# A recommender tower on one core: the weights' load moved, the stages reordered, and the pairs packed in three K blocks

## What was changed

The load of the pair weights no longer waits for the first Gram half. The stage list is reordered. The pairs are laid out in three blocks of nine Gram columns: each block holds its own triangle, in three copies, and a 9 by 9 square with the next block. `PAIR_ROWS` is 126 before and after. For the last tile, transpose, packing, turn, copy and layer-1 products go block by block, and ScalarE no longer takes part in that packing.

```diff
+BLOCKS = 3
+BLOCK = SLOTS // BLOCKS
+TRIANGLES = [(first, JLOW, first + JLOW - 1) for first in range(0, BLOCK, JLOW)]
+SQUARE_AT = sum(js * kept for _, js, kept in TRIANGLES)
+PAIR_ROWS = SQUARE_AT + BLOCK * BLOCK
...
-    order.append(early.pop(0))
-    order += [("gram", 0, 0), ("gram", 0, 1), *early, ("one_hot", WHOLE), *fills(2, lots[:1]), ("turn", 0)]
-    order += [("gram", 1, 0), *fills(2, lots[1:2]), *layer1(0, 0, 1),
-              ("gram", 1, 1), *layer1(0, 2, 3), *fills(2, lots[2:3]),
-              ("turn", 1), ("layer2", 0, 0), *fills(2, lots[3:]), ("layer2", 0, 1)]
-    order += [("gram", 2, 0), *layer1(1, 0, 1),
-              ("gram", 2, 1), *layer1(1, 2, 3), *fills(3, lots[:1]),
-              ("turn", 2), ("layer2", 1, 0), *fills(3, lots[1:2]), ("layer2", 1, 1),
-              *layer1(2, 0, 1), ("layer3", 0), *fills(3, lots[2:3]), ("gram", 3, 0),
-              *layer1(2, 2), *fills(3, lots[3:4]), *layer1(2, 3), *fills(3, lots[4:])]
-    order += [("gram", 3, 1), ("layer2", 2, 0), ("layer2", 2, 1), ("dense", 3, 0),
-              ("turn", 3), ("dense", 3, 1), ("dense", 3, 2), ("layer3", 1),
-              *layer1(3, 0, 1, 2, 3), ("layer2_both", 3), ("layer3", 2), ("layer3", 3)]
+    order += [("gram", 0, 0), ("one_hot", WHOLE), ("gram", 0, 1), *early,
+              ("gram", 1, 0), ("turn", 0), *layer1(0, 0, 1), ("gram", 1, 1), *layer1(0, 2, 3)]
+    order += [("layer2", 0, 0), ("turn", 1), *fills(2, lots[:1]), ("layer2", 0, 1), *fills(2, lots[1:2]),
+              *layer1(1, 0, 1), ("layer3", 0), *fills(2, lots[2:3]), *layer1(1, 2, 3),
+              *fills(2, lots[3:]), ("gram", 2, 0), ("layer2", 1, 0), ("gram", 2, 1), ("layer2", 1, 1)]
+    order += [("layer3", 1), *fills(3, lots[:1]), ("turn", 2), *layer1(2, 0, 1), *fills(3, lots[1:2]),
+              *layer1(2, 2, 3), ("gram", 3, 0), ("layer2", 2, 0), *fills(3, lots[2:3]), ("layer2", 2, 1),
+              *fills(3, lots[3:4]), ("layer3", 2), *fills(3, lots[4:]), ("gram", 3, 1),
+              *[("dense", 3, m) for m in range(UNIT_BLOCKS1)],
+              ("turn_block", 3, 0), ("turn_block", 3, 1), ("layer1_block", 3, 0), ("turn_block", 3, 2),
+              ("layer1_block", 3, 1), ("layer1_block", 3, 2), ("layer2_both", 3), ("layer3", 3)]
...
             sp.dma_start(w_dense_parts[:], w_dense).then_inc(w_dense_in, 16)
-            sp.wait_ge(gram_done, 1)
             sp.dma_start(w_pairs_sb[:], w_pairs).then_inc(w_pairs_in, 16)
...
+                elif stage == "turn_block":
+                    act.wait_ge(block_done, block + 1)
+                    copy(pairs[:, block, :], pairs_block_bank(block)).then_inc(block_copied, 1)
...
                 elif stage == "gram" and of[1] == 1:
                     dve.wait_ge(gram_done, 2 * of[0] + 2)
-                    nc.vector.transpose(gram[:], ...).then_inc(gram_turned, 1)
-                    for jq in packed_by("dve", of[0]):
-                        last = copy(packed[:, :, PAIR_AT[jq]:PAIR_AT[jq] + KEPT[jq]],
-                                    gram[:, JLOW * jq:JLOW * (jq + 1), 0:KEPT[jq]])
+                    for block in range(BLOCKS):
+                        js = slice(BLOCK * block, BLOCK * (block + 1))
+                        nc.vector.transpose(gram[:, js, :], ...[:, js]).then_inc(block_turned, 1)
+                        for n in range(len(TRIANGLES)):
+                            copy(*triangle(n, slice(block, block + 1)))
+                        copy(*square(block)).then_inc(block_packed, 1)
...
+            def turn_block(t, block):
+                pe.wait_ge(block_packed, block + 1)
...
+                nc.tensor.transpose(pairs_block_bank(block), packed[:, block, :], ident).then_inc(block_done, 1)
+            def layer1_block(t, block):
+                pe.wait_ge(block_copied, block + 1)
+                for m in range(UNIT_BLOCKS1):
+                    product = nc.tensor.matmul(layer1_sums(t, m), w_pairs_sb[:, block, m * P:(m + 1) * P],
+                                               pairs[:, block, :], start=False, stop=(block == BLOCKS - 1))
```

More of the change, by code:

```diff
@@ L69 @@
 JLOW = 3
-JQ = SLOTS // JLOW
 HALF_SAMPLES = SAMPLES_AT_ONCE // 2
-KEPT = [JLOW * (jq + 1) - 1 for jq in range(JQ)]
-PAIR_AT = [sum(KEPT[:jq]) for jq in range(JQ)]
-PAIR_ROWS = sum(KEPT)
+BLOCKS = 3
+BLOCK = SLOTS // BLOCKS
+TRIANGLES = [(first, JLOW, first + JLOW - 1) for first in range(0, BLOCK, JLOW)]
+TRIANGLE_AT = [sum(js * kept for _, js, kept in TRIANGLES[:n]) for n in range(len(TRIANGLES))]
+SQUARE_AT = sum(js * kept for _, js, kept in TRIANGLES)
+PAIR_ROWS = SQUARE_AT + BLOCK * BLOCK
 GATHERS_PER_BANK = 4
@@ L88 @@
 FILL_BANKS = 3
-SPLIT_JQ = 6
 OUTPUTS_AT = HALF_BLOCKS1 * TILE
@@ L101, in pair_rows, with put @@
 def pair_rows():
[L103 to L109, removed]
+    rows = np.full((PAIR_ROWS, BLOCKS), -1)
+    def put(row, block, i, j):
+        a, b = sorted((FEATURE_OF_SLOT[i], FEATURE_OF_SLOT[j]))
+        rows[row, block] = D + a * (FEATURES - 1) - a * (a - 1) // 2 + b - a - 1
+    for block in range(BLOCKS):
+        own, other = BLOCK * block, BLOCK * ((block + 1) % BLOCKS)
+        for (first, js, kept), at in zip(TRIANGLES, TRIANGLE_AT):
+            for j in range(first, first + js):
+                for i in range(j):
+                    put(at + (j - first) * kept + i, block, own + i, own + j)
+        for j in range(BLOCK):
+            for i in range(BLOCK):
+                put(SQUARE_AT + j * BLOCK + i, block, other + i, own + j)
     return rows
@@ L222, in dlrm_tower @@
         columns = sb("columns", [P, BATCH, SLOTS])
[L223 to L226, removed]
+        gram = sb("gram", [P, SLOTS + 1, QUADRANT])
+        packed = sb("packed", [P, BLOCKS, PAIR_ROWS])
+        pairs = sb("pairs", [PAIR_ROWS, BLOCKS, TILE])
+        w_pairs_sb = sb("w_pairs_sb", [PAIR_ROWS, BLOCKS, HIDDEN1])
         w_dense_parts = sb("w_dense_parts", [P, 2, HIDDEN1])
@@ L258, in layer2_sums, with triangle, square, pairs_block_bank @@
             return layer_bank[half][:, 0:TILE]
[L260 to L265, removed]
+        def triangle(n, blocks):
+            first, js, kept = TRIANGLES[n]
+            step = BLOCK * (QUADRANT + 1)
+            own = gram[:].rearrange("p j i -> p (j i)")[:, 0:BLOCKS * step].rearrange("p (b x) -> p b x", x=step)
+            src = own[:, blocks, first * QUADRANT:(first + js) * QUADRANT].rearrange("p b (j i) -> p b j i", i=QUADRANT)
+            dst = packed[:, blocks, TRIANGLE_AT[n]:TRIANGLE_AT[n] + js * kept]
+            return dst.rearrange("p b (j i) -> p b j i", i=kept), src[:, :, :, 0:kept]
+        def square(block):
+            other = BLOCK * ((block + 1) % BLOCKS)
+            return (packed[:, block, SQUARE_AT:].rearrange("p (j i) -> p j i", i=BLOCK),
+                    gram[:, BLOCK * block:BLOCK * (block + 1), other:other + BLOCK])
+        def pairs_block_bank(block):
+            return (pairs_bank, layer_bank[1], pairs_bank)[block][0:PAIR_ROWS, 0:TILE]
         def bank_complete(t, m):
@@ L298, in dlrm_tower @@
         pairs_packed = sem("pairs_packed")
-        packed_by_act = sem("packed_by_act")
+        block_turned = sem("block_turned")
+        block_packed = sem("block_packed")
+        block_done = sem("block_done")
+        block_copied = sem("block_copied")
         pairs_done = sem("pairs_done")
@@ L426, in _ @@
                         split_hi(ahead)
-                elif stage == "gram" and of[1] == 1 and packed_by("act", of[0]):
-                    act.wait_ge(gram_turned, of[0] + 1)
-                    for jq in packed_by("act", of[0]):
-                        last = copy(packed[:, :, PAIR_AT[jq]:PAIR_AT[jq] + KEPT[jq]],
-                                    gram[:, JLOW * jq:JLOW * (jq + 1), 0:KEPT[jq]])
-                    last.then_inc(packed_by_act, 1)
                 elif stage == "turn":
@@ L435, in _ @@
                     copy(pairs[:].rearrange("c j n -> c (j n)"),
-                         pairs_bank[0:PAIR_ROWS, 0:JLOW * TILE]).then_inc(pairs_copied, 1)
+                         pairs_bank[0:PAIR_ROWS, 0:BLOCKS * TILE]).then_inc(pairs_copied, 1)
+                elif stage == "turn_block":
+                    block = of[1]
+                    act.wait_ge(block_done, block + 1)
+                    copy(pairs[:, block, :], pairs_block_bank(block)).then_inc(block_copied, 1)
+                elif stage == "layer1_block" and of[1] == BLOCKS - 1:
+                    for b in range(HALF_BLOCKS1):
+                        act.wait_ge(layer1_done, UNIT_BLOCKS1 * of[0] + b + 1)
+                        nc.scalar.activation(hidden1[:, b, :], layer1_sums(of[0], b), ACT.Relu,
+                                             bias=consts[:, C_B1 + b:C_B1 + b + 1]).then_inc(hidden1_ready[0], 1)
                 elif stage == "layer1" and of[1] < HALF_BLOCKS1:
@@ L495, in _ @@
                         copy(*fill_copy(k)).then_inc(copied["dve"], 1)
+                elif stage == "gram" and of[1] == 1 and of[0] < TILES - 1:
```

(56 more changed lines are left out.)

## The computation

```python
e = jnp.stack([tbl_0[ids[:, 0]], ..., tbl_25[ids[:, 25]]], axis=1)        # 512 x 26 x 128
combined = jnp.concatenate([dense[:, None, :], e], axis=1)                # 512 x 27 x 128
inter = jnp.einsum('bnd,bmd->bnm', combined, combined)
z = jnp.concatenate([dense, inter[:, _TRIU_I, _TRIU_J]], axis=1)          # 128 + 351
h = jnp.concatenate([z, dense], axis=1)                                   # 607
h = jnp.maximum(h @ W_top1 + b_top1, 0.0)                                 # 607 x 512
h = jnp.maximum(h @ W_top2 + b_top2, 0.0)                                 # 512 x 256
y = h @ W_top3                                                            # 256 x 1
```

## Where the time went without the edit

| what | value |
|---|---|
| runs | 108.46 us median (108.01 to 111.59) |
| profiled execution | 107.39 us, span 105.5 us |
| busy share of the span | PE 87%, PEld 73%, GpSimd 63%, VectorE 53%, ScalarE 44% |
| PE busy in 46 to 54, 54 to 62, 62 to 70 us | 6.26, 5.05, 6.87 of 8.00 us |
| PE busy in 70 to 78, 78 to 86 us | 7.59, 7.91 of 8.00 us |
| granted clock in those five stretches | 1.00, 0.89, 0.90, 1.00, 1.00 |
| DMA share in those five stretches | 0.43, 0.71, 0.24, 0.21, 0.24 |

### One profiled run, no edit

One profiled execution on the slowest core, in us unless ns is written; L12 is line 12 of the kernel. 1 busy time (PEld: TensorE's weight loads), 2 busy tenths in 40 slices (PEclk: granted clock), 3 DMA queues, 4 the chain that ended last, 5 costly groups with the idle time before them and its releaser, 6 DMA issues.

```text
span 105.5 us, 3411 instructions
## 1 busy us (share of the span) xinstructions
PE 91.5 (87%) x1483; PEld 76.5 (73%) x1483; DVE 56.0 (53%) x175; ACT 46.6 (44%) x70; POOL 66.4 (63%) x70
## 2 busy tenths in 40 slices
PE   5945999999999899989738196998999999999992
PEld 2304868878768687868638185897898999899991
DVE  4059299999989999899607000044305430125120
ACT  5026476787687886779602140405020504204210
POOL 0778787777777777777877777777777775000000
PEclk9997699999999999999999959999999999999998
DMA  1899999999999999992269622222212122000000
GB/s 42 218 263 228 241 240 235 243 225 224 225 227 230 227 227 212 244 300 87 56 188 250 207 59 58 73 54 51 56 50 56 50 56 62 19 6 0 0 0 1
DMA packets 6110, 14.48 MB, mean 137 GB/s; under 512 B 1872, under 2 KB 2000, under 8 KB 6096
## 3 DMA queue, kind: packets, MB, share of 16 engines
q1 hardware_dynamic: 3984, 9.94, 40.5%
q0 software_dynamic: 2112, 4.33, 16.5%
HBM read 14.26 MB, written 0.00 MB: 135 GB/s over the span
## 4 chain that ended last, share of the span: by engine, by line
PE 37%; POOL 37%; issue 13%; DMA 8%; DVE 2%; ACT 0%
POOL gathered L360 37%; PE gram_banks L577 11%; PE layer_bank L611 7%; DMA gathered<-gathered_tables,gather_ids 7%; PE layer_bank L626 5%; PE fill_bank L555 4%; PE layer_bank L602 3%; PE fill_bank L611 2%; PE pairs_bank L589 2%; DMA gather_ids<-ids_gather 2%; PE gram_banks L626 2%; PE layer_bank L637 2%; DVE gram L499 1%; DVE packed L504 1%; PE fill_bank L602 1%
## 5 line engine op out<-in xcount | busy, mean ns | idle before, releaser
L360 POOL DMA_INDIRECT gathered<-gathered_tables,gather_ids x50 | 51.1, 1022 | 17.3 <-issue 14.9
L542 PE MATMUL fill_bank<-one_hot,table_hi 125*128 125x512 f32 (+1 forms) x80 | 31.3, 413 | 3.7 <-ACT table_hi L405 2.8
L424 ACT COPY columns<-fill_bank 128x512 f32<-128x512 f32 (+3 forms) x27 | 21.5, 809 | 25.9 <-PE fill_bank L555 21.0
L463 DVE TENSOR_SCALAR one_hot<-shifted_ids 125x512 fp32r<-125x512 f32 (+1 forms) x80 | 27.9, 419 | 4.2 <-ACT shifted_ids L397 4.2
L542 PE MATMUL fill_bank<-one_hot,table_lo 125*128 125x512 f32 (+1 forms) x80 | 29.0, 380 | 0.0
L542 PEld LDWEIGHTS fill_bank<-one_hot,table_hi 125*128 125x128 f32 x80 | 16.0, 202 | 8.7 <-ACT table_hi L405 3.3
L360 POOL DMA_INDIRECT gathered<-gathered_tables,mixed_ids x16 | 15.1, 943 | 4.9 <-issue 4.9
L577 PE MATMUL gram_banks<-columns 128*27 128x27 f32 x1024 | 14.2, 196 | 3.9 <-issue 2.7
L542 PEld LDWEIGHTS fill_bank<-one_hot,table_lo 125*128 125x128 f32 x80 | 15.2, 189 | 2.7
L577 PEld LDWEIGHTS gram_banks<-columns 128*27 128x27 f32 x1024 | 12.4, 109 | 6.4 <-issue 4.8
L499 DVE STREAM_TRANSPOSE gram<-gram_banks 128x864 f32<-128x864 f32 x4 | 4.3, 1083 | 23.0 <-PE gram_banks L577 23.0
(11 more groups left out here) (36 smaller groups left out, 47.7 us busy)
## 6 DMA issues: line engine op xcount, KB each, us to landing
table_raw<-tbl SPq DMA_DIRECT2D x10, 448.0 KB
spread_ids<-ids_one_hot SPq DMA_DIRECT2D x10, 256.0 KB, 10.8
gathered<-gathered_tables,gather_ids POOLq DMA_INDIRECT x50, 8.1
w_pairs_sb<-w_pairs SPq DMA_DIRECT2D x1, 756.0 KB
table_raw<-tbl SPq DMA_DIRECT2D x10, 52.0 KB
w_dense_parts<-w_dense SPq DMA_DIRECT2D x1, 512.0 KB, 11.9
w_sb<-w SPq DMA_DIRECT2D x1, 512.0 KB, 7.1
dense<-dense_t SPq DMA_DIRECT2D x1, 256.0 KB, 10.4
```

The costliest lines, as they stand in the source:

```text
L360: pool.indirect_dma_start(out=gathered[:, t, k, :], out_offset=None, in_=gathered_tables, in_offset=bass.IndirectOffsetOnAxis(ap=rows, axi ...
L424: copy(*fill_copy(k)).then_inc(copied["act"], 1)
L463: nc.vector.tensor_scalar(one_hot[0:ROW_PARTS, q % ONE_HOT_RING, c, first:], shifted_ids[0:ROW_PARTS, q % SPLIT_RING, first:], float(c), N ...
L542: last = nc.tensor.matmul(fill_bank[k % FILL_BANKS][:, 0:BATCH - first], part[0:ROW_PARTS, q % SPLIT_RING, c, :], one_hot[0:ROW_PARTS, q % ...
```

## On the chip

The changed kernel is slower: 113.48 us median (111.79 to 116.68, 10 runs) against 108.33 us (107.35 to 111.59, 10 runs) for the kernel before. The profiled execution took 111.39 us, its span 109.3 us (105.5 before).

A forecast was written before the change was run, and what follows sets the result against it. GpSimd's gathers, then a serial tail of TensorE, ScalarE and VectorE, were taken as the bound; 0.6 to 1.2 us plus 1.5 us gained, 2.1 to 2.7 off 108.46, gave 106.0 us, range 104.5 to 107.9.

The forecast's parts named there:

- GpSimd's gathers bound the kernel, the last one landing at about 90.5 us: GpSimd's 66 back-to-back gathers: last issued at 87.89 us whatever other engines do, landing about 2.6 us later; then a serial tail.
- The early weights and the new order remove most of the standstill: TensorE in 54 to 62 us: weights some 7 us earlier and gather-free stages first remove most of some 3 us idle.
- Recovered idle time covers the layer 2 and 3 put ahead of the last Gram half, so the last lot is turned at 90.6 to 91.2 us: TensorE before the last Gram half: recovered idle about covers the moved products; last lot turned 0.6 to 1.2 us sooner.
- In blocks, layer 2 of the last tile begins 4.6 us after the Gram half instead of 6.1, 1.5 us gained: Tail behind the last Gram half: block 0 products start after 1.5 us, layer 2 some 4.6 us after, 1.5 gained.
- The rival of half the clock in the tail: TensorE, waiting for lots in 75 to 91 us, runs the tail's 6 us at half clock: about 111.5 us; slower 0.06.

## Afterwards

### Why the prediction was wrong

The prediction was 106.0 us, faster; the kernel took 113.48 us, a ratio of 1.039. The main cause: towards the end the time is set by TensorE's own list of work, not by GpSimd's gathers, and the change made TensorE reach the last Gram half 5.0 us later (97.46 against 92.49 us of the span) while only 1.2 us were given back behind it. From TensorE's first Gram half to its last, 2.4 us of standstill and 2.7 us of products were added (6.3 us more in all; the first Gram half had started 1.35 us earlier).

- **GpSimd's gathers bound the kernel, the last one landing at about 90.5 us.** Their times did not move (last issue at 87.77 us, 87.89 before), and the last one landed 2.5 us after its issue, but it held nothing up: TensorE turned the last lot at 96.75 us, some 6 us after the forecast landing. With two waits of TensorE (1.5 and 0.5 us) taken out of the changed kernel's order, the profiled execution started its last Gram half 1.8 us earlier and its span was 1.8 us shorter, 1.3 us of it from those waits, with the last gather issued at 87.98 us. That kernel's times are too few and too wide to show the gain by themselves (ratio 1.029, interval 1.013 to 1.044).
- **The early weights and the new order remove most of the standstill.** This step failed. The wait of 2.5 us for gathers did come from the weights' traffic, and it left; but from the first to the last Gram half TensorE stood for 8.2 us instead of 5.9. Stages put next to what they depend on now wait for it, 3.9 us in all: 1.5 us for a relu queued behind VectorE's packing, 1.0 and 0.9 us for lots turned right ahead of a Gram half, 0.5 us for turned pairs. The old order had other stages in between. The waits that go with TensorE's instruction loads rose too, from 2.7 to 3.6 us. In the old order, alone, the early weights gained nothing (ratio 1.005, interval 0.999 to 1.011): the wait for gathers moved to 49 to 53 us and grew to 3.9 us, and the granted clock was 0.54 in 54 to 62 us (0.89 before). In the new order, which wants fewer gathers just then, they do help: with the weights late again it took a ratio of 1.060 instead of 1.039.
- **Recovered idle time covers the layer 2 and 3 put ahead of the last Gram half, so the last lot is turned at 90.6 to 91.2 us.** This step failed with the one ahead of it: the lot was turned at 96.75. Nothing was recovered, so the 2.7 us of products came on top of the added standstill. With the early weights and the old order, the kernel with those products ahead and with the blocks started its last Gram half 2.9 us later than the one without either, and won 1.2 us behind it: ratio 1.027 against 1.005.
- **In blocks, layer 2 of the last tile begins 4.6 us after the Gram half instead of 6.1, 1.5 us gained.** It began 4.9 us after it (99.43 to 104.33), and from the start of that Gram half to the end 1.2 us were gained: near. The products of the first block were to start 1.5 us after the Gram half and started 2.1 us after it (101.54), since TensorE turns the second block ahead of them and waited 0.56 us for its packing. But it is no gain of the blocks by themselves. Where layer 2 of the third tile stayed behind the last Gram half, the blocks alone took a ratio of 1.007 (0.998 to 1.015), since that layer had covered VectorE's transpose and packing all along. So the 1.2 us are bought with the products moved ahead.
- **The rival of half the clock in the tail** is not what happened: in the profiled execution the granted clock is 1.00 in every stretch from 46 to 102 us, and two executions at a mean clock of 0.998 still took 112.25 and 112.49 us.

By the ratios the loss comes in steps: 1.005 with the early weights alone, 1.027 with the blocks and the products moved ahead as well, 1.039 with the rest of the order. The last step, some 1.1 us of span, is smaller than the intervals, and what it is worth by itself stays open. One run speaks against pricing the moved products by that second step alone. When the third tile's layer 2 and layer 3 were put back behind the last Gram half in the changed kernel, the time did not fall but rose (1.056, interval 1.049 to 1.064). In its profiled execution TensorE lost 1.6 us at the clock's lower level (0.79 granted in 86 to 94 us) ahead of the stages moved; why its other executions were slower as well stays open, and with it what those products cost in the new order.

### What to carry to other kernels

Where one engine is near 100% busy on the way to the end (7.6 to 7.9 of 8 us here before the change), an external feed that finishes earlier than that engine gets to it isn't the bound; add up that engine's work and waits first, and count work moved ahead of the last dependent stage in full unless a wait is shown there to take it in; then measure it, since the run that moved it back here did not return the time. A wait seen in a list of stages goes only if something independent takes its place: before moving a stage, look at what it covered. The burst of weights delayed gathers at both places where it was tried (2.5 us of waiting late, 3.9 us early, in the old order), so it is best put where the next gathers wanted have long landed.

### What the runs showed of the hardware

TensorE's "issue" waits in and around the Gram halves go with its instruction loads. The instruction queue moved 0.18 MB in 11 transfers, 16 KB each. In the records of the trace such a transfer ends at 53.04 and 63.51 us in the kernel before, and TensorE goes on at 54.48 and 64.87; in the changed kernel transfers end at 53.43, 61.28, 64.71 and 79.71 us, and it goes on at 54.95, 62.65, 66.11 and 81.09: 1.36 to 1.52 us behind the end every time. The other transfers have no such wait behind them. At 62.65 the products also need ScalarE's copy of the turned pairs, which ends at 61.49, so some 0.5 us of that wait would be there anyway. The DMA view of the changed kernel from 60.2 to 61.4 us has one of them (transfers, MB, share of 16 engines):

```profile
q8 instruction: 1, 0.02, 4.9%
```

These waits come to 2.7 us before and 3.6 us after. With the weights late in the new order the transfer began only at 58.49 us, and TensorE stood for 3.42 us inside a Gram half; the wait ended 1.38 us after the transfer. That the weights held the transfer back fits a DMA share of 0.67 in 54 to 62 us, but no run isolates it. The Trainium skill, "Runtime: NRT & Kernel Launch", section "Instruction fetch mechanics", says that instructions come in blocks of 16 KiB, 256 instructions, and that the cost of crossing a boundary is "mostly hidden". The trace agrees on the size; a Gram half is 128 matmuls and 128 weight loads in 1.9 us, one such block, and in and around two (before) and four (after) of the transfers the cost is not hidden.

The granted clock fell to its lower level, 1.2 GHz, with standstills of 3.9 and 4.3 us at 49 to 53 us: 0.54 and 0.50 granted in 54 to 62 us with the weights early in the old order, without and with the blocks. In the kernel before, with a standstill of 2.5 us at 58 to 60 us, it was 0.89 in 54 to 62 and 0.90 in 62 to 70 us.
